# Places of their own for the last four units and the tail of a graph-attention layer

**Profile.** One profiled execution on the slowest core, in us unless ns is written; L12 is line 12 of the kernel. 1 busy time (PEld: TensorE's weight loads), 2 busy tenths in 40 slices (PEclk: granted clock), 3 DMA queues, 4 the chain that ended last, 5 costly groups with the idle time before them and its releaser, 6 DMA issues.

```text
span 4085.7 us, 62795 instructions
## 1 busy us (share of the span) xinstructions
PE 3893.3 (95%) x22148; PEld 1674.1 (41%) x22148; DVE 3292.5 (81%) x5620; ACT 3074.0 (75%) x5698; POOL 3442.6 (84%) x1737
## 2 busy tenths in 40 slices
PE   6799999999999999999999999999999999999996
PEld 3234444444444434444434444434444444333333
DVE  3688888888888888888888888888888888888873
ACT  5687777877777887777787777777777877667762
POOL 3688988889888888888888988888988889888785
PEclk9999999999999999999999999999999999999998
DMA  7644364434534446334554335533354443523200
GB/s 214 200 151 128 103 165 142 126 122 129 159 120 133 128 134 174 107 110 134 149 158 128 114 104 159 167 123 120 120 156 139 129 124 120 149 91 96 88 21 16
DMA packets 441947, 526.03 MB, mean 129 GB/s; under 512 B 22305, under 2 KB 352033, under 8 KB 441633
## 3 DMA queue, kind: packets, MB, share of 16 engines
q1 hardware_dynamic: 441632, 522.02, 43.1%
HBM read 404.50 MB, written 117.44 MB: 128 GB/s over the span
## 4 chain that ended last, share of the span: by engine, by line
PE 66%; DVE 16%; ACT 9%; issue 4%; DMA 2%; POOL 1%; SPq 1%; DVEq 0%; POOLq 0%; ACTq 0%
PE ctx_ps L837 20%; PE slot L807 15%; DVE probs L1214 12%; PE bank L877 10%; PE den_ps L820 8%; ACT slot L1119 6%; PE bank L773 4%; PE bank L868 3%; PE bank L781 2%; DVE mask L1195 2%; PE bank L851 2%; ACT cols_sign L989 1%; DMA adj_cols<-in_adj 1%; PE bank L753 1%; POOL pairs L1514 1%
## 5 line engine op out<-in xcount | busy, mean ns | idle before, releaser
L1214 DVE TENSOR_TENSOR probs<-slot,mask 128x512 f32<-128x512 f32 x4096 | 2569.2, 682 | 636.2 <-ACT slot L1119 595.9
L1514 POOL TENSOR_TENSOR pairs<-probs 128x1024 f32<-128x1024 f32 x1024 | 2418.0, 2376 | 430.0 <-DVE probs L1214 417.0
L1119 ACT ACTIVATE slot<-slot 128x512 f32<-128x512 f32 x4096 | 2155.7, 586 | 810.1 <-PE slot L807 803.4
L807 PE MATMUL slot<-q_stack,k_stack 128*128 128x512 f16 x4096 | 1232.7, 384 | 94.5 <-DVE probs L1214 86.1
L837 PE MATMUL ctx_ps<-probs,v_sb 128*32 128x512 f32 x8192 | 994.8, 604 | 0.0
L807 PEld LDWEIGHTS slot<-q_stack,k_stack 128*128 128x128 f16 x4096 | 356.8, 97 | 1113.6 <-DVE probs L1214 710.6
L868 PE MATMUL bank<-yT,w_sb 128*128 128x512 f32 x1024 | 510.2, 602 | 9.4 <-ACT yT L1068 1.2
L877 PE MATMUL bank<-w_sb,mlp 128*128 128x256 f32 x2048 | 495.4, 383 | 0.6 <-DVE mask L1195 0.4
L820 PE MATMUL den_ps<-pairs,ones 128*32 128x512 f32 x3584 | 462.8, 595 | 5.6 <-POOL pairs L1514 5.6
L877 PEld LDWEIGHTS bank<-w_sb,mlp 128*128 128x128 f32 x2048 | 382.6, 190 | 98.7 <-issue 26.4
L837 PEld LDWEIGHTS ctx_ps<-probs,v_sb 128*32 128x32 f32 x8192 | 217.7, 110 | 451.3 <-issue 354.0
(11 more groups left out here) (105 smaller groups left out, 2330.3 us busy)
## 6 DMA issues: line engine op xcount, KB each, us to landing
adj_cols<-in_adj SPq DMA_DIRECT2D x256, 512.0 KB, 3.6
adj_rows<-in_adj SPq DMA_DIRECT2D x256, 512.0 KB, 4.7
qk_dram<-mlp SPq DMA_DIRECT2D x64, 512.0 KB, 4.4
q_stack<-qk_dram SPq DMA_DIRECT2D x256, 128.0 KB, 4.2
k_stack<-qk_dram SPq DMA_DIRECT2D x56, 512.0 KB, 7.7
yT<-in_x SPq DMA_DIRECT2D x33, 512.0 KB, 3.9
qk_dram<-mlp SPq DMA_DIRECT2D x64, 256.0 KB, 2.5
y<-h_dram SPq DMA_DIRECT2D x32, 512.0 KB, 5.5
```

The source lines that it names most:

```text
L807: pe.matmul(slots[half][:, e, :], k_stack[:, h, kt * P:(kt + 1) * P], q_stack[:, h, :], start=True, stop=True).then_inc(scored, 1)
L1119: act.activation(slots[half][:, e, :], slots[half][:, e, :], ACT.Exp, scale=EXP_SCALE) \
L1214: dve.tensor_tensor(probs[:, s % PR, j, :], slots[half][:, e, :], mask[:, at, :], ALU.mult) \
L1514: gp.tensor_tensor(pairs[:, m % 2, heads], probs[:, a, heads], probs[:, a + 1, heads], ALU.add) \
```

**Timings so far.**

| what | value |
|---|---|
| time, median of 3 runs | 4087.56 us |
| time of the profiled execution | 4087.57 us |
| its span in the profile | 4085.7 us |
| TensorE matmul busy (PE) | 3893.3 us, 95% |
| VectorE busy (DVE) | 3292.5 us, 81% |
| ScalarE busy (ACT) | 3074.0 us, 75% |
| GpSimd busy (POOL) | 3442.6 us, 84% |
| chain that ended last | PE 66%, DVE 16%, ACT 9%, issue 4% |
| matmuls of the QKV pieces alone (L773, L781) | 248.2 us and 121.6 us |

**Task.**

```python
h = jnp.maximum(_layernorm(x), 0.0)
allowed = (adj > 0) | (swapaxes(adj, 1, 2) > 0) | eye
q, k, v = split(h @ Wqkv.T + bqkv)                 # 8 heads of 32
attn = softmax(where(allowed, (q / sqrt(32)) @ k.T, -inf))
y = layernorm(h + (attn @ v) @ Wo.T + bo, ln1_g, ln1_b)
z = layernorm(y + relu(y @ W1.T + b1) @ W2.T + b2, ln2_g, ln2_b)
out = x + z
```

**Modification.** Units 28 to 33 (those whose `prep` is None) take their places from a third set of tables, `*_LAST`. The instructions, their operands and their waits stay; the order in which an engine meets them changes. The tables hold no QKV pieces (T, Q, K, V, N, and what belongs to them on the other engines).

The old places of those pieces that the diff moves furthest, or that are spoken of later:

| engine | piece: old place, new place |
|---|---|
| TensorE | B0: (12,0), (10,0); A1a: (7,0), (6,2); C3b: (18,0), (17,0); M4: (19,0), (18,2); C5a: (20,0), (20,1); D1d: (28,0), (27,0); D2d: (29,1), (28,1); C0a: (13,0), (13,0) |
| ScalarE | z_eps: (1,1), (2,1); y_eps: (8,0), (8,1); n1: (9,1), (9,1); B0: (12,0), (11,1); C3: (18,1), (17,1); sign4: (18,0), (15,1); sign5: (20,1), (18,1) |
| VectorE | recip1: (2,0), (3,0); st01: (7,1), (6,1), now ahead of y1 (7,0); y_agg: (7,1), (8,0); scale0: (21,1), (20,1); D2: (29,0), (28,1); D3: (30,1), (31,0) |
| GpSimd | z_pow: (0,0), (1,0); diag3: (6,0), (5,2); x2: (15,0), (15,2) |
| SyncE | cols4: 15, 8; rows4: 15, 10; cols5: 15, 13; rows5: 17, 13; xres: 22, 25; y: 27, 28 |

```diff
--- before.py
+++ after.py
@@ -129,6 +129,37 @@
             "y": 30, "Q": 30, "cols0": 30, "K": 30, "V": 30}
 
 
+PE_LAST = {"M0": (3, 1), "A0a": (4, 2), "A0b": (6, 1), "A1a": (6, 2), "A1b": (7, 0), "M1": (7, 1), "B0": (10, 0),
+           "M2": (11, 0), "B1": (12, 1), "C0a": (13, 0), "C0b": (13, 0), "C1a": (14, 1), "M3": (14, 2),
+           "C1b": (14, 2), "C2a": (15, 0), "C2b": (16, 1), "C3a": (16, 1), "C3b": (17, 0), "C4a": (18, 1),
+           "C4b": (18, 1), "M4": (18, 2), "C5a": (20, 1), "C5b": (20, 2), "C6a": (21, 0), "C6b": (22, 0),
+           "C7a": (22, 0), "M5": (22, 0), "C7b": (22, 2), "D0a": (23, 0), "D0b": (24, 1), "D0c": (24, 2),
+           "D0d": (25, 0), "D1a": (26, 0), "D1b": (26, 2), "D1c": (26, 2), "M6": (26, 2), "D1d": (27, 0),
+           "D2a": (28, 0), "D2b": (28, 1), "D2c": (28, 1), "D2d": (28, 1), "M7": (30, 2),
+           "D3a": (29, 1), "D3b": (30, 1), "D3c": (30, 1), "D3d": (30, 1)}
+
+ACT_LAST = {"sign0": (1, 0), "copy1": (1, 1), "z_eps": (2, 1), "zn01": (3, 1), "zn23": (3, 1), "sign1": (4, 1),
+            "sign2": (7, 1), "y_eps": (8, 1), "n1_01": (9, 1), "n1_23": (9, 1), "B0": (11, 1), "B1": (12, 0),
+            "C0": (13, 1), "sign3": (13, 1), "C1": (15, 0), "sign4": (15, 1), "C2": (17, 1), "copy0": (17, 1),
+            "C3": (17, 1), "sign5": (18, 1), "C4": (20, 0), "C5": (21, 0), "C6": (22, 0), "C7": (22, 1),
+            "sign6": (26, 0), "sign7": (28, 0)}
+
+DVE_LAST = {"zs3": (1, 0), "z_agg": (1, 0), "turn1": (1, 1), "recip1": (3, 0), "M0": (3, 0), "scale1": (3, 1),
+            "y0": (6, 0), "st01": (6, 1), "M1": (7, 0), "y1": (7, 0), "st23": (7, 1), "y_agg": (8, 0),
+            "M2": (11, 0), "M3": (14, 0), "turn0": (17, 1), "M4": (18, 1), "recip0": (19, 1), "scale0": (20, 1),
+            "M5": (22, 0), "D0": (24, 1), "zs0": (26, 0), "M6": (26, 1), "D1": (28, 0), "D2": (28, 1),
+            "zs1": (29, 1), "zs2": (30, 1), "D3": (31, 0), "M7": (31, 0)}
+
+POOL_LAST = {"diag0": (1, 0), "z_pow": (1, 0), "zg": (2, 0), "zo": (3, 0), "diag1": (3, 1), "y_pow": (3, 2),
+             "diag2": (3, 2), "diag3": (5, 2), "x1a": (7, 0), "diag4": (8, 0), "x1b": (8, 1), "diag5": (9, 2),
+             "diag6": (12, 0), "quad5": (12, 0), "diag7": (13, 1), "quad6": (14, 0), "x2": (15, 2)}
+
+SP_LAST = {"rows0": 0, "q1": 0, "cols1": 0, "k1_0": 0, "k1_1": 0, "k1_2": 0, "rows1": 2, "vg1": 5, "cols2": 6,
+           "rows2": 7, "cols3": 7, "out": 8, "rows3": 8, "k1_3": 8, "cols4": 8, "q0": 9, "rows4": 10, "k0_0": 10,
+           "cols5": 13, "rows5": 13, "cols6": 19, "k0_1": 20, "k0_2": 20, "k0_3": 21, "xres": 25, "rows6": 25,
+           "cols7": 25, "vg0": 26, "rows7": 28, "y": 28, "cols0": 28}
+
+
 PE_START = ("M0.0", "T0.0", "T1.0", "K0.0", "K1.0", "Q0.0", "Q1.0", "V0.0", "V1.0", "bo", "T0.1", "T1.1", "K0.1", "K1.1",
             "M1.0", "Q0.1", "Q1.1", "N.0", "V0.1", "V1.1")
 ACT_START = ("sign0.0", "x_eps.0", "h01.0", "h23.0", "bias", "T0.0", "T1.0", "x_eps.1", "K0.0", "K1.0", "high_K.0", "h01.1",
@@ -147,8 +178,9 @@
 
 
 PE_STEPS, ACT_STEPS, DVE_STEPS, POOL_STEPS, SP_STEPS = (
-    (by_place(first), by_place(table)) for first, table in (
-        (PE_FIRST, PE_AT), (ACT_FIRST, ACT_AT), (DVE_FIRST, DVE_AT), (POOL_FIRST, POOL_AT), (SP_FIRST, SP_AT)))
+    (by_place(first), by_place(table), by_place(last)) for first, table, last in (
+        (PE_FIRST, PE_AT, PE_LAST), (ACT_FIRST, ACT_AT, ACT_LAST), (DVE_FIRST, DVE_AT, DVE_LAST),
+        (POOL_FIRST, POOL_AT, POOL_LAST), (SP_FIRST, SP_AT, SP_LAST)))
 
 
 def of(tag, standard):
@@ -171,7 +203,7 @@
 
     def at(self, steps, place):
 
-        return steps[min(self.n, 1)].get(place, [])
+        return steps[0 if self.n == 0 else 1 if self.prep is not None else 2].get(place, [])
 
     def piece(self, tag):
 
```

**Predicted.** It took the loop of scores, exp and mask to pace each unit's first part and TensorE the second; 2 us from four units, 1.9 and 0.7 us from the tail gave about 4.6 us, so 4083 us, range 4073 to 4089.

**After the run.** About level: a run takes 0.43% less time than it did.

The changed kernel takes 4072.68 us (median of 6 runs, 4070.91 to 4075.26) against 4087.85 us for the kernel before in the same runs (6 runs, 4085.94 to 4094.91). The medians differ by 15.2 us, 0.37%. The ratio of the two, estimated from all their runs, is 0.9957 with a 95% interval of 0.9946 to 0.9968, which is 13 to 22 us. The profiled execution took 4072.76 us, with a span of 4071.0 us.

A forecast was written before the change was run, and what follows sets the result against it.

The forecast's parts named there:

- the unit term: Units 28 to 31: 0.5 us of TensorE's 9.1 us idle time won back in each, 2 us, the weakest term.
- the first part: Unit before the C pieces: the loop of scores, exp and mask sets the pace and holds TensorE's idle time.
- The second part: Unit from the C pieces on: TensorE busy throughout, so it can only shorten by work that leaves it.
- the residual sum that leaves its place ahead of the last pairs: Tail, end of unit 31: x2 now behind the last pairs, so the last denominators come about 1.9 us sooner.
- The 0.7 us for the statistics: Tail, unit 32: first half taken before the second projection bank is ready, removing about half of 1.41 us.
- strongest way to a slower kernel: Step 10: B0 at (10,0) waits for the first norm, 2.08 us; about 4093 us; slower by over 0.2% 0.10.

The follow-up runs named there:

- the one with the late places alone: Kernel before with new places only for pieces that stood at step 13 (pair 7) or later, and SyncE's new order; 4082.96 us, ratio 0.9982.
- the one with the early places alone: Kernel before with new places only for pieces that stood before step 13 (pair 7 on GpSimd), SyncE's order kept; 4082.39 us, ratio 0.9974.

**Why the prediction was wrong.**

**What made the 15.2 us.** Most of it comes from the four units without QKV, where the profiled pair shows 13.1 us. The new order itself is worth about 8.7 us there. TensorE's clock, which was at half of its speed in three stretches of these units instead of eight, is worth 4.4 us. With TensorE's gaps filled with unneeded matmuls in both orders, so that the clock fell twice in one and never in the other, the new order was still 10.8 us faster (4070.32 against 4081.16 us). The tail behind the units gave 3.2 us more.

**The step that failed: the size of the unit term.** The prediction took the idle time of TensorE, 9.1 us in 123, as what a better order could win back, and counted 0.5 us of it in each of the four units, because only one group of four transposes comes earlier in the first part. The profiled pair shows 3.1, 2.8, 2.7 and 4.5 us. It rightly placed the idle time: 8.4 of the 9.1 us lie in steps 0 to 12. But it gave next to nothing to the pieces of VectorE, ScalarE and GpSimd that leave the way of the loop, left SyncE's table out, and never priced the clock, though the row that it used to show the idle time had PEclk 0.83 in it. The second part, held to be full, gave 0.9 us a unit.

*The clock.* These are windows of the kernel before, then of the kernel after, at steps 0 to 3 and around step 9 of unit 31 (PEclk is the third number from the end):

```profile
3892.00:3902.00 10.00, 7.48 (x34) 1.71 (x33) 7.62 (x17) 6.77 (x16) 8.44 (x6) 0.83 0.01 1
3922.00:3932.00 10.00, 7.57 (x36) 1.86 (x34) 6.32 (x16) 7.81 (x18) 8.22 (x6) 0.83 0.02 8
```

```profile
3885.00:3895.00 10.00, 7.21 (x41) 1.94 (x45) 9.28 (x20) 8.11 (x19) 10.00 (x5) 1.00 0.00 0
3915.00:3925.00 10.00, 8.32 (x58) 2.70 (x62) 8.16 (x14) 8.97 (x19) 7.50 (x6) 1.00 0.00 0
```

A mean of 0.83 means that a third of those 10 us ran at 1.2 GHz and not at 2.4 GHz. What that does is on the chain of step 1 of unit 31, before and after:

```profile
3894.85 0.49 PE slot L807
3895.34 3.39 PE ctx_ps L837 x16
3898.74 0.86 PE den_ps L820 x8
```

```profile
3887.82 0.39 PE slot L839
3888.22 1.85 PE ctx_ps L869 x16
3890.07 0.86 PE den_ps L852 x8
```

The same 16 matmuls take 3.39 us at the lower clock and 1.85 us at full clock, and the step is 1.6 us longer. They stand in the one place of an early step where TensorE is on the chain, so the price is paid in full. With unneeded matmuls in nearly all of TensorE's gaps the kernel before had two stretches of half clock instead of eight and became faster, 4081.16 against 4090.36 us, though by its trace 3.1 us of its time are a longer end of the program; unit 29, now without half clock, went from 123.0 to 120.4 us. The Trainium skill ("TensorE: Matmul & The Clock Gate", "Part 1: The HAM clock gate") names the same two levels and says that the throttled state is the default and activity releases it; the runs here agree, with PEclk 1.00 over all four units once the gaps of the new order were filled.

Set against the lengths of the old order without half clock, from the kernel with filled gaps (120.4 us a unit, 112.9 us for unit 31, and an estimated 122.3 us for unit 28, its 123.9 us less one stretch at the 1.6 us measured in unit 30), the clock cost the kernel before 10.2 us in its eight stretches, and the changed kernel, set against the 118.6, 118.5, 118.5 and 111.7 us of the new order with filled gaps, 5.8 us in its three (one of them twice as long). The difference, 4.4 us, is the clock's share of the 13.1 us in this pair of traces. How much of it is luck of one pair? In four kernels with the old places in steps 0 to 12 (the kernel before, the one with the late places alone, the one with a few unneeded matmuls, the one with only the residual sum moved) 13 of 16 units fell to half clock at step 1 or 3. In two with the new early places and no unneeded matmuls (the changed kernel, and the one with the early places alone) one unit of eight did. At step 9 the new places did little: 14 of 16 units against 6 of 8. A fall at step 1 or 3 lengthened the step by 1.2 to 1.7 us, so by these counts the clock's share would be 3 to 5 us, an estimate.

*The order.* TensorE's timeline in steps 2 and 3 of unit 30, before and after; the brackets hold its idle time:

```profile
3777.05 0.39 PE L807 MATMUL slot<-q_stack,k_stack 128*128 128x512 f16 x1 [0.85 <-DVE probs L1214]
3777.65 0.39 PE L807 MATMUL slot<-q_stack,k_stack 128*128 128x512 f16 x1 [0.21 <-DVE probs L1214]
3779.13 1.21 PE L807 MATMUL slot<-q_stack,k_stack 128*128 128x512 f16 x2 [1.09 <-DVE probs L1214]
```

```profile
3772.77 0.39 PE L839 MATMUL slot<-q_stack,k_stack 128*128 128x512 f16 x1 [0.85 <-DVE probs L1246]
3773.37 0.39 PE L839 MATMUL slot<-q_stack,k_stack 128*128 128x512 f16 x1 [0.21 <-DVE probs L1246]
3773.97 0.39 PE L839 MATMUL slot<-q_stack,k_stack 128*128 128x512 f16 x1 [0.21 <-DVE probs L1246]
3774.57 0.39 PE L839 MATMUL slot<-q_stack,k_stack 128*128 128x512 f16 x1 [0.21 <-DVE probs L1246]
```

In the old order VectorE inverts the denominators (a reciprocal and a transpose, 0.95 us) between two mask products of an even step, and TensorE's next scores wait 1.09 us. In the new order this stands behind the products that precede TensorE's long turn of weighted values, and the gap is 0.21 us. The last two scores before took 1.21 us where two at full clock take about 0.6: this is also where the clock fell. This gap may be why the clock fell at step 3 in the old order, in 9 of the 13 units. It can't be why it fell at step 1 in the other 4, as it comes later, and neither was tried by itself.

With the clock at full speed the new order is worth 1.9 us in units 29 and 30, 1.2 us in unit 31, and, by the estimate above, about 3.7 us in unit 28: 8.7 us. Of this, 0.9 us in each of units 28 to 30 and 0.1 us in unit 31 lie in steps 13 to 31, some 1.0 us a unit in steps 0 to 12, and the 1.8 us that unit 28 has more than its neighbours are put down to SyncE's table. Which of the late pieces shortens steps 13 to 31 was not isolated. The prediction held that this stretch could not shorten because TensorE was busy throughout. These are steps 13 to 31 of unit 29, before and after, with the same 416 matmuls:

```profile
3695.70:3768.92 73.22, 72.56 (x416) 31.28 (x414) 59.83 (x94) 49.67 (x92) 60.15 (x30) 1.00 0.28 87
```

```profile
3692.20:3764.52 72.32, 72.02 (x416) 31.60 (x415) 58.49 (x94) 50.16 (x91) 58.49 (x29) 1.00 0.29 88
```

TensorE's idle time went from 0.66 to 0.30 us, and its busy time fell by 0.54 us: a TensorE that counts as busy still had room.

*Unit 28.* It opens a batch. SyncE issues its transfers in order, and the old table has the V load, which waits for the unit before, ahead of the adjacency and Q. ScalarE then waited for the columns of adj. This is the kernel before, its waits at 3521 to 3545 us (engine, line, waited for: us in total, times, longest):

```profile
ACT cols_sign L989 <- DMA adj_cols<-in_adj: 1.7, 1, 1.7
DVE mask L1195 <- DMA adj_rows<-in_adj: 1.3, 1, 1.3
```

In four kernels with the old SyncE order ScalarE's wait is 1.7 to 3.5 us; in three with the new one neither wait appears, as the V load (vg1) stands five steps later. With the new early places but the old SyncE order, steps 4 to 6 of unit 28 took 13.3 us against 10.0 us in the changed kernel. The prediction did not look at this table.

**The tail.** The prediction gave 1.9 us to the residual sum that leaves its place ahead of the last pairs, and called the tail firmer than the units. The last pairs came only 0.3 us sooner for it: they ended 7.0 us after the start of the last exp before, and 6.7 us after it in all four kernels with the new place. With this move alone GpSimd stood idle for 1.96 us until TensorE's denominators had freed the pairs' buffer, and the last mask product had ended only 0.3 us before the pairs could begin. A duration on the chain is worth its length only until the next releaser.

All the same, the move alone brought the tail from 77.9 to 75.9 us, close to the forecast, by a way that the forecast did not have; so that size was luck. Before, VectorE's product for ctxT came just after GpSimd had begun a sum of its own:

```profile
4018.32 2.34 POOL L1498 TENSOR_TENSOR z<-z,rows 128x1024 f32<-128x1024 f32 x1 [2.19 <-ACT z L1087]
```

```profile
4018.72 2.48 DVE L1238 TENSOR_TENSOR ctxT<-ctxT,rden 128x512 f32<-128x512 f32 x1
```

It took 2.48 us, and ended 0.54 us after GpSimd's sum. The Trainium skill ("SBUF — State Buffer", "SBUF: two separate sides") says that a VectorE instruction with two inputs in SBUF and a GpSimd instruction that reads SBUF exclude each other for a whole instruction; these two lines agree. With the residual sum behind the last pairs GpSimd comes to its next sum 2 us later, and the product is done by then. This is the kernel with only the residual sum moved:

```profile
4024.27 0.69 DVE L1242 TENSOR_TENSOR ctxT<-ctxT,rden 128x512 f32<-128x512 f32 x1
```

```profile
4026.22 2.35 POOL L1502 TENSOR_TENSOR z<-z,rows 128x1024 f32<-128x1024 f32 x1 [2.18 <-ACT z L1091]
```

The clock has a part in it too. In the four kernels with the old place GpSimd's sum began 10.5 us after the start of the last exp; the product took 2.48, 2.48 and 2.70 us in the three whose last eight denominator matmuls took 1.7 to 1.9 us, and 0.69 us in the fourth (the one with a few unneeded matmuls), where they took 1.1 us at full clock and the product came sooner. In the four with the new place the sum began 12.5 to 12.6 us after it, and the product took 0.69 us each time, at either clock. So the 1.8 us need both the old place and the lower clock.

The 0.7 us for the statistics were about right: from the end of the projection to the aggregation it is 2.16 us before and 1.65 us after, 0.5 us. The remaining 0.6 us of the 3.2 us are a mixed result of the tail's matmuls: 0.9 us less for the last denominators, which ran at the lower clock before (1.98 us) and not after (1.11 us), 1.2 us more for the projection, and 0.9 us less for what follows the norm. At which of them the clock is low differs from one execution to the next.

**The other side.** The forecast's strongest way to a slower kernel, TensorE held at B0 for the four activations of the first norm, did not happen: step 10 is 1.9 us in both traces.

**The account.** Order 8.7 us in the units and 0.8 us in the tail; the product that no longer collides 1.8 us, order and clock together; clock 4.4 us in the units and 0.6 us in the tail; units 0 to 27 came out 1.5 us longer. That is 14.8 us for the profiled pair. The two kernels with filled gaps, which differ in little but the order, are 10.8 us apart.

**What to carry to other kernels.**

Read the granted clock in every row that shows an engine idle, and price it: in a loop whose pace other engines set, TensorE's gaps look free, but the matmuls behind them can run at half speed just where they are on the chain. Look at the places of all engines, SyncE too, before giving a re-ordering a small share of the idle time; a piece belongs where the engine that waits for its owner is busy with something long. Before crediting a move with the duration that it takes off the chain, ask what the next instruction will wait for then, and what the moved piece will push away from what: here the second was worth six times the first.

**What the runs showed of the hardware.**

The clock fell to half although TensorE was never idle for over about 2.0 us at a stretch in the early steps of units 29 to 31, and in the kernel before it was busy 6.8 to 7.9 us of each 10 us window with PEclk 0.83 there. That share alone doesn't tell: the changed kernel has windows with 7.2 and 7.4 us that read 1.00, and one with 8.0 us that reads 0.83. Unneeded matmuls in these gaps left the steps that hold them as long as before to 0.1 us, and enough of them saved time. In unit 29 a window of the old order with nearly all gaps filled, and one of the kernel before at about the same steps, read:

```profile
3676.00:3686.00 10.00, 7.82 (x51) 2.35 (x48) 8.02 (x19) 8.46 (x19) 7.87 (x5) 1.00 0.38 132
```

```profile
3677.00:3687.00 10.00, 7.05 (x34) 1.56 (x33) 7.00 (x18) 7.56 (x17) 8.12 (x5) 0.83 0.39 135
```

Where the clock falls differs from one execution to the next: with the old early places and no or few unneeded matmuls it fell at step 1 in some units and at step 3 in others, never at both in one unit, so two traces alone overstate or understate what an order is worth. Between kernels with the same places the step lengths of unit 29 away from these stretches repeat to 0.1 us, but for 0.6 us in one trace.

A VectorE product of 128x512 with two inputs in SBUF took 0.69 us alone and 2.48 us when a GpSimd sum had begun 0.40 us before it.
